# A scatter of edges handed out per finished slice of a matrix product, and beside five short stages

### What is the reference?

```python
x = x + gnn0(layernorm(x))     # relu(segment_sum(w * x[src], dst) @ weight)
x = x + moe0(layernorm(x))     # top 2 of 16 experts, then a layer norm with gamma, beta
x = x + gnn1(layernorm(x))     # x @ w_self + segment_sum(w * x[src], dst) @ w_neigh + bias
x = x + moe1(layernorm(x))     # top 2 of 8 experts
x = x + gnn2(layernorm(x))     # two layers of attention along the edges, grouped by dst
x = x + moe2(layernorm(x))
x = x + gnn3(layernorm(x))     # three rounds of segment_sum, matmuls and batch norm
x = x + moe3(layernorm(x))     # top 1 of 32 experts
```

### Which lines change?

The columns are handed out otherwise. In both products GpSimd issues five columns at the start and five after each of the first 29 finished slices, that is 150 columns per product and none in the last column group. The other 92 go beside short stages: 10 beside the projection of layer 0, 20 beside the gate's product of the MoE of layer 0 (one at the start and one per written tile), 18 beside its `combine`, 22 beside its layer norm, and the last 22 beside the projection of layer 1, one per written tile. The wait for all columns moves to the gate's product of the MoE of layer 1.

```diff
+    def paced(self, pool, passed, marks, count):
+
+        for n in range(marks):
+            if n:
+                pool.wait_ge(passed, n)
+            self.columns(pool, min(count, COLS - self.next))
+
     def finish(self, pool):
...
             def _(pool):                       # spmm
                 if beside:
-                    beside(pool)
+                    beside(pool, used, (GROUPS - 1) * slices)
...
             def _(pool):                       # dense
                 if ahead:
                     ahead.clear()
+                if beside:
+                    beside(pool, written, NT)
...
             def _(pool):                       # project
                 if beside:
-                    beside(pool)
+                    beside(pool, written, NT)
...
+            @block.gpsimd
+            def _(pool):                       # combine
+                if beside:
+                    beside(pool)
...
-            combine(nc, K, picks, r.weights, K.xn, K.agg)
-            layer_norm(nc, K, K.agg, K.agg, affine=after, residual=True)
+            combine(nc, K, picks, r.weights, K.xn, K.agg, beside=beside[1])
+            layer_norm(nc, K, K.agg, K.agg, affine=after, residual=True, beside=beside[2])
...
-    project(nc, K, K.agg, [A["L0_gnn_weight"]], None, None, None)
+    project(nc, K, K.agg, [A["L0_gnn_weight"]], None, None, beside[3])
...
-        beside = [lambda pool: of_nodes.columns(pool, COLS // 2), lambda pool: of_nodes.columns(pool, COLS - COLS // 2 - 16),
-                  of_nodes.finish]
+        beside_slices = lambda pool, used, slices: of_nodes.paced(pool, used, slices, 5)
+        beside_moe = (lambda pool, written, tiles: of_nodes.paced(pool, written, tiles - 5, 1),
+                      lambda pool: of_nodes.columns(pool, 18), lambda pool: of_nodes.columns(pool, 22))
+        beside_tiles = lambda pool, written, tiles: of_nodes.paced(pool, written, tiles, 1)
+
+        beside = [beside_slices, beside_slices, beside_tiles, lambda pool, written, tiles: of_nodes.columns(pool, 10)]
...
-                        2, None, ACT.Gelu),
+                        2, None, ACT.Gelu, beside=(lambda pool, written, tiles: of_nodes.finish(pool), None, None)),
```

More of the change, by code:

```diff
@@ L1307, in _, with dense @@
                 steps(dve, NT, 5, last_op, normalise)
-def dense(nc, K, sources, weights, bias, outs, norm=None, ahead=None):
+def dense(nc, K, sources, weights, bias, outs, norm=None, ahead=None, beside=None):
     width = sum(o[0] for o in outs)
@@ L1727, in _, with combine @@
                 steps(dve, n, 2 * R, 2, step)
-def combine(nc, K, picks, weights, first, dst, relu=False):
+def combine(nc, K, picks, weights, first, dst, relu=False, beside=None):
     G = 5
@@ L1768, in _, with route @@
                         ins.then_inc(added, 1)
-def route(nc, K, r, gate, experts, picks, mode, ahead):
+def route(nc, K, r, gate, experts, picks, mode, ahead, beside):
     gate_w, gate_b = gate
@@ L1782, in route @@
         found_i = big.sb("found_i", [P, NT], I32)
-        dense(nc, K, [K.x], [[gate_w]], gate_b, [(experts, "sb", logits, None)], norm=(K.xn, K.table), ahead=ahead)
+        dense(nc, K, [K.x], [[gate_w]], gate_b, [(experts, "sb", logits, None)], norm=(K.xn, K.table), ahead=ahead, beside=beside)
         with stage(nc) as st:
@@ L1851, in route, with moe @@
         items_of_slots(nc, K, lane[:, :], chunk[:, :], token[:, :], r.home[:, :], r.idx[:, :])
-def moe(nc, K, gate, w1, b1, w2, b2, picks, mode, func, relu_out=False, after=None):
+def moe(nc, K, gate, w1, b1, w2, b2, picks, mode, func, relu_out=False, after=None, beside=(None, None, None)):
     experts = w1.shape[0]
@@ L1858, in moe @@
         ahead = Second(st, w2)
-        route(nc, K, r, gate, experts, picks, mode, ahead)
+        route(nc, K, r, gate, experts, picks, mode, ahead, beside[0])
         routed_ffn(nc, K, r, w1, b1, w2, b2, func, ahead)
@@ L2684, in build @@
             lambda: moe(nc, K, (A["L0_ffn_gate_w"], A["L0_ffn_gate_b"]), A["L0_ffn_w1"], A["L0_ffn_b1"], A["L0_ffn_w2"], A["L0_ffn_b2"],
-                        2, "softmax_of_top", ACT.Relu, after=(A["L0_ffn_gamma"], A["L0_ffn_beta"])),
+                        2, "softmax_of_top", ACT.Relu, after=(A["L0_ffn_gamma"], A["L0_ffn_beta"]), beside=beside_moe),
             lambda: layer1_gnn(nc, K, A, beside),
             lambda: moe(nc, K, (A["L1_ffn_Wg"], A["L1_ffn_bg"]), A["L1_ffn_W1"], A["L1_ffn_b1"], A["L1_ffn_W2"], A["L1_ffn_b2"],
-                        2, None, ACT.Gelu),
+                        2, None, ACT.Gelu, beside=(lambda pool, written, tiles: of_nodes.finish(pool), None, None)),
             lambda: layer2_gnn(nc, K, A),
```

### What does the profiler show before the change?

The page is one execution under the profiler, slowest core; times in us unless marked ns, Lnnn a source line. Parts: engine busy times, 40 slices in busy tenths (PEclk is TensorE's granted clock), DMA queues, the critical chain, the costliest instruction groups (busy, mean ns, idle before and its releaser), DMA issues. The chain is left out here.

```text
span 7297.6 us, 86625 instructions
## 1 busy us (share of the span) xinstructions
PE 5324.1 (73%) x22758; PEld 3428.3 (47%) x22807; DVE 2802.9 (38%) x6714; ACT 1458.0 (20%) x3735; POOL 2218.7 (30%) x2209
## 2 busy tenths in 40 slices
PE   3510859739694398956888876888877969898954
PEld 2410537414693135844555444555476934444443
DVE  4270679400424002244666645676434220202052
ACT  2220225100130001211333322333322310101020
POOL 3357020360052700414556406665100500000014
PEclk7555579859697598878889877999787989999966
DMA  0000013204374041645888717888412644333334
GB/s 14 1 1 1 1 72 133 112 23 148 114 211 135 24 140 59 177 143 189 266 261 278 234 46 243 277 287 278 116 50 88 204 142 140 115 119 130 104 76 113
DMA packets 484683, 960.54 MB, mean 132 GB/s; under 512 B 112650, under 2 KB 292469, under 8 KB 481719
## 3 DMA queue, kind: packets, MB, share of 16 engines
q1 hardware_dynamic: 324902, 640.54, 26.3%
q0 software_dynamic: 114208, 281.05, 12.9%
q10 hardware_dynamic: 45296, 35.56, 1.6%
HBM read 737.19 MB, written 219.74 MB: 131 GB/s over the span
## 5 line engine op out<-in xcount | busy, mean ns | idle before, releaser
L1206 PE MATMUL banks<-ring,xn 128*128 128x512 f32 (+1 forms) x3500 | 1444.0, 568 | 398.9 <-issue 278.3
L1206 PEld LDWEIGHTS banks<-ring,xn 128*128 128x128 f32 x3500 | 643.7, 195 | 1200.0 <-issue 1182.8
L1033 POOL DMA_INDIRECT rows<-pairs,idxr x832 | 934.6, 1123 | 639.3 <-DVE prod L1977 401.5
L2091 PE MATMUL banks<-agg,hotT 128*128 x1664 | 502.5, 437 | 181.0 <-DVE prod L1977 104.4
L394 POOL DMA_INDIRECT dst_table<-nodes_pay,nodes_row x392 | 380.2, 970 | 816.4 <-DVEq L1180 477.2
L394 POOL DMA_INDIRECT bin_table<-bins_pay,bins_row x392 | 403.6, 1030 | 590.8 <-ACTq L795 204.7
L2091 PEld LDWEIGHTS banks<-agg,hotT 128*128 128x128 f32 x1664 | 330.1, 214 | 267.3 <-issue 215.5
L2194 ACT ACTIVATE x<-banks x832 | 325.4, 391 | 507.3 <-PE banks L2107 378.4
L1678 PE MATMUL banks<-second,hT 128*128 x1544 | 391.7, 393 | 38.1 <-ACT hT L1696 14.0
L1663 PE MATMUL banks<-xT,w1r 128*128 128x128 f32 x3088 | 405.8, 284 | 17.8 <-DVE xT L1716 12.5
L1663 PEld LDWEIGHTS banks<-xT,w1r 128*128 128x128 f32 x3088 | 384.5, 201 | 21.3 <-DVE xT L1716 10.1
(11 more groups left out here) (379 smaller groups left out, 7883.4 us busy)
## 6 DMA issues: line engine op xcount, KB each, us to landing
ring<-adjacency SPq DMA_DIRECT2D x145, 1280.0 KB
spill<-rows SPq DMA_DIRECT2D x208, 512.0 KB
vals<-spill SPq DMA_DIRECT2D x208, 512.0 KB
w1r<-in_L_ffn_W SPq DMA_DIRECT2D x114, 512.0 KB
adjacency<-strips SPq DMA_DIRECT2D x13, 3200.0 KB
w1r<-in_L_ffn_w SPq DMA_DIRECT2D x65, 512.0 KB
rows<-home_rows SPq DMA_DIRECT2D x35, 640.0 KB
ring<-adjacency SPq DMA_DIRECT2D x25, 640.0 KB
```

Of the source, the lines that this page charges most:

```text
L1033: nc.gpsimd.indirect_dma_start(rows[:, row, :], None, table, bass.IndirectOffsetOnAxis(ap=idxr[:, at + g:at + g + 1], axis=0))\
L1206: last = nc.tensor.matmul(K.ps[2 * (g % 2) + o][:, 0:wd], x[:, t * D + o * P:t * D + (o + 1) * P], ring.buffer[:, n % R, 0:wd // cols, q * ...
L2091: last = nc.tensor.matmul(queries(c, part)[:, n % 2 * D:(n % 2 + 1) * D], hotT[:, c % 2, n * P:(n + 1) * P], tile_of(q, at[n]), start=True ...
```

### How long did it take before?

| | us |
|---|---|
| time, median of 3 runs | 7268.18 (7258.85 to 7268.91) |
| the profiled execution: its time, its span | 7299.35, 7297.6 |
| TensorE busy in the span (PE) | 5324.1 (73%) |
| GpSimd busy (POOL) | 2218.7 (30%) |
| granted TensorE clock, mean | 0.801 |
| product of layer 0 (L1206), from the span's start | 1378 to 1846 |
| product of layer 1 (L1206) | 2330 to 2779 |

### What happened to the run time?

The edit saved 4.9% of the run time.

| | before | after |
|---|---|---|
| time, median, us | 7268.55 (7258.85 to 7275.02, 4 runs) | 6909.34 (6900.21 to 6912.14, 4 runs) |
| ratio to before | 1 | 0.9505, 95% interval 0.9488 to 0.9521 |
| span of the profiled execution, us | 7297.6 | 6898.5 |
| product of layer 0, product of layer 1, us | 468, 449 | 273, 272 |

The kernel is 359 us faster. Forecast were 6978 us and a range of 6890 to 7150 us, so the time lies inside it, 69 us under the forecast.

What follows compares the result with a forecast made beforehand. The prediction took TensorE to set the time in the two products, held by the scatter beside it. 7268 - 337 (crawl won back) + 47 (columns beside short stages) = 6978 us, range 6890 to 7150.

Steps and rivals of the forecast that it cites:

- What the scatter costs in the products: Both products: undisturbed each would take 268 us, so they lose 200 + 181 = 381 us beside the scatter.
- Some crawling stays, 22 us per product: Both products after the change: about 22 us of crawl each remain, so 381 - 44 = 337 us come back.
- That brake is what counts: Both products: the scatter pauses 2.3 us per slice, longer whenever TensorE falls behind, so cannot run on during the crawl.
- The 92 columns beside short stages, 47 us: Short stages: VectorE's loops and the gate's product may starve beside the columns moved there, costing 47 us.
- The strongest way to a slower kernel: Products: 2.3 us pause far below 19 us recovery; each slice crawls, 591 us per product, kernel near 7,550 us.
- A supply of instructions that the scatter starves: Products' slow stretch: supposed reason, not shown, for a matmul record only every 2.80 us, waiting for "issue".

### Why was the prediction right, and which steps of it failed?

The main cause of the gain: before, GpSimd issued 196 and 180 columns of the scatter without a rest beside two products, and after some 40 us of that TensorE fell to one record per 2.80 us instead of 0.43. The change puts a rest of 2.5 us after every five columns, and TensorE never falls: the two products take 273 and 272 us instead of 468 and 449, together 372 us less, against 359 that the kernel gained. With the rests alone taken out (150 columns at once per product, everything else of the change kept) the kernel took 7184 us; with a rest of 2.26 us made by GpSimd itself, tied to nothing, it took 6896 us. So the rests do it, not the smaller number of columns beside the products: the 92 columns moved to short stages account for the step from 7264 to 7184.

Point by point:

- *What the scatter costs in the products.* The prediction took the undisturbed product from the pace of the later column groups, 268 us, and so a loss of 381 us. Right: the products now take 273 and 272 us.
- *Some crawling stays, 22 us per product.* This failed in size: none stays. TensorE is busy 271.33 of 273 us; the products of layer 3, with no scatter beside them, take 268.9 us from the first record to the last, against 271.3 and 270.8 us here, so some 2 us per product are left.
- *"That brake is what counts": the scatter waits whenever TensorE falls behind.* This step failed as a mechanism. TensorE never fell behind, so the brake never held the scatter longer than its rest of 2.5 us; a rest by the clock without any brake gives the same time (6896 against 6909 us). The brake has a force of its own only where the rest is missing: with seven columns per slice, as long as the slice itself, the kernel took 6936 us, 27 us above the change, where without rest and brake it takes 7184. There the scatter waited for a semaphore that came late rather than for TensorE: in the product of layer 0 the last record of the eighth slice started at 1451.07 us, and GpSimd went on at 1461.83, where with five columns per slice 0.9 us lie between the two (1399.99 and 1400.87 for the second slice).
- *The 92 columns beside short stages, 47 us.* This failed in size: the stages changed by 0, +5, 0, +1 and -4 us, 2 us in sum. With the crawl that did not stay this is more than the 69 us by which the forecast was too long. Bursts of 10 to 22 columns last 13 to 28 us, less than the 40 us that TensorE lasts in a product; that this saves the stages on VectorE as well was not tried.
- *The strongest way to a slower kernel: a rest of 2.3 us is too short, since recovery took 19 us.* It did not come. (The 7550 us named for it are rough: with its 591 us per product the sum is 7533 us, or 7580 with the 47 us.) Those 19 us are no property of a rest: the crawl outlasts the last column by some 20 us after 196 columns, 16 us after 150 and 4 us after 50, about 0.1 us for each column issued without a rest.
- *A supply of instructions that the scatter starves*, called not shown. One half came out: with every matmul of the products split in two, a record still comes every 2.80 us, so the crawl is a price per instruction. The other half failed: what comes late is not the instructions but the report that they are done, the rise of a semaphore. In the kernel before, the first eviction on ScalarE, which waits for the semaphore that the 100th record of TensorE raises, starts 31 records after it:

```profile
1460.01 1.01 PE L1206 MATMUL banks<-ring,xn 128*128 128x512 f32 x1 [1.79 <-issue]
...
1548.22 1.08 ACT L1217 ACTIVATE agg<-banks 128x512 f32<-128x512 f32 x2 [185.30 <-DMA adjacency<-strips]
```

31 records with their weight loads are 62 instructions which TensorE had on record and the other engines did not yet see as done. With the matmuls split in two the distance is again 88 us and 31 records (1504.28 and 1592.52). The Trainium skill, in "Advanced Engine Details and Errata", section "Engine Queue Depths", gives TensorE's queue 64 entries, and the trace agrees in size, with 62.

SyncE (SPq in the rows), which fetches a slice into the ring each time TensorE has reported one more as used, shows the same in the kernel before, together with the last record of the eighth slice:

```profile
1492.21 0.36 SPq L1154 DMA_DIRECT2D ring<-adjacency  x1
...
1628.03 1.01 PE L1206 MATMUL banks<-ring,xn 128*128 128x512 f32 x1 [1.79 <-issue]
...
1650.44 0.87 SPq L1154 DMA_DIRECT2D ring<-adjacency  x2
```

The fetch at 1492.21 us waited for the fourth slice. The last record of that slice had started at 1414.65 us, among the 84 undisturbed ones, so its report came 78 us later: reports fall behind while the matmuls still run at full pace. The two fetches within 0.87 us waited for the seventh and the eighth slice, whose last records started at 1572.01 and 1628.03 us. TensorE needs 8.6 us for a slice even undisturbed, so the eighth had been worked off before and only its report was missing. TensorE thus keeps its pace until some 62 instructions are unreported, and then gets on at the pace of the reports: the fourth, fifth and sixth slice are reported 56 us apart (1492.21, 1548.21 and 1604.21), 2.80 us for each of 20 records. With the change a report follows the record by 0.6 us (1391.41 and 1392.04 for the first slice). Why the reports come late beside columns issued without a rest stays open; that a rest sets them free is shown.

### What carries over to other kernels?

Indirect DMAs issued by GpSimd without a rest slowed a busy TensorE sixfold here (2.80 instead of 0.43 us per record), though the DMA engines were nearly idle (a share of 0.09 in the crawl). Look for records at an even distance that wait for "issue", in the stretch in which GpSimd issues, and compare the record that raises a semaphore with the time at which another engine goes on. Break the issue into bursts well under the time that TensorE lasts, here 25 columns in 32 us with a rest of 11 us between. What gave the rest (a semaphore of TensorE, or idle work on GpSimd) did not matter, and the semaphore cost nothing that the times show.

### What did the runs show of the hardware that was not expected?

- The price of the crawl is 1.40 us per instruction of TensorE (weight load or matmul), for matmuls of 512 and of 256 columns alike, against 0.43 us per pair of both when undisturbed at 512 columns.
- TensorE's records ran 88 us ahead of the semaphores which they raise in the crawl, against 0.6 us undisturbed. Reports can be late without a loss: with bursts of 25 columns SyncE went on 9.7 us after the last record of the eighth slice had started (1453.24 and 1462.95 us), and all 700 records ran through.
- TensorE lasted 82 to 94 records at 512 columns (38 to 43 us) and 78 at 256 (19 us, a single run) before the crawl began: nearer to a number of instructions than to a time. With three bursts of fifty columns per product it lasted 39 us again after a rest of 52 us.
- The crawl goes on after the last column, by about 0.1 us per column issued without a rest. In those 20 us of the kernel before almost nothing moves on the DMA engines (a share of 0.00 from 1626 to 1645 us), so what is worked off there is not data of the scatter.
- With seven columns per slice rests of 3.6 to 5.4 us after every 21 to 35 columns nearly sufficed: 6936 us against 6909.
